# Layer 0's cross-attention in one pass with a running maximum, and TensorE multiplying zeros in the waits of the small stages

## The edit

- The first pass of layer 0 is gone. While TensorE scores and weighs chunk c it also forms, for chunk c+1, 32 rough score blocks (32 contraction rows, 448 columns, the matmuls marked m) from the keys already projected; VectorE reduces each from PSUM by itself. A running maximum is kept, and its negative is spread to the extra query row of each chunk: GpSimd or VectorE multiplies the identity by the maxima, four matmuls (R) sum it, ScalarE copies the rows.
- What was summed so far is rescaled once a chunk: exp of the fall of the maximum (ScalarE), four matmuls (F), a copy, and a VectorE product on the PSUM accumulator.
- The value tiles are copied out of PSUM by ScalarE instead of VectorE. The order of the work within a chunk is the list LIST (S scores of the next tile, W weighing, K keys, V values, L the test whether clipping is needed); all K, m, V, R, F, L share three PSUM banks in turn.
- The mask is halved five times on GpSimd before it is reduced; the sum of the absolute FFN weights and the thresholds move from the first pass to the last chunk, and so does the start of the ternary rounding on GpSimd.
- Layer 1's pass for the maxima: 4 instead of 14 warming matmuls ahead of it, its first group is split before the queries are copied, and the row of its maxima is handed over in two halves after 12 matmuls of zeros.
- In nearly every wait of the small stages TensorE multiplies zeros: 4 to 95 matmuls of 256 bf16 columns into a bank that nobody reads.

```diff
 NSUP = NCH // 2
-WARM_UP = 14
+WARM_UP = 4
+TURN_WARM = 12
 UNIT = 2 * P
...
+LIST = [["K0", "F", "K1", "S", "K2", "K3", "W", "m", "m", "m", "V0", "V1", "m", "m", "V2", "V3", "m", "m"]]
+LIST += [["S", "m", "m", "m", "W", "m", "m"]] * 5
+LIST += [["W", "R0", "R1", "V4", "V5", "V6", "R2", "R3", "L", "", "", "S"]]
+UNITS = 2 * H
+
+
...
+def use_bank(n):
+    return 5 + n % BANKS
...
+def unit_of(m):
+
+    t, r, e, n = m // 16, m % 4, m // 4 % 2, m // 8 % 2
+    return t, r, e, n, 8 * t + 2 * r + e
...
+            def spread_max(c):
+
+                sp.wait_ge(S["e0_top"], 4 * c + 4)
+                carry_wait()
+                sp.wait_ge(S["e0_nm"], 16 * c)
+                sp.dma_start(rows_d, qs[96:97, :].bitcast(F32)).then_inc(S["e0_row_out"], 16)
+                sp.wait_ge(S["e0_row_out"], 16 * c + 16)
+                carry_wait()
+                sp.wait_ge(S["e0_ok"], HALVES * c)
+                load(nm[:, :], rows_d.partition_broadcast(P).rearrange("p o n -> p (o n)"), "e0_nm")
+
...
+            def spread_half(c, b):
+
+                pool.wait_ge(S["e0_chain"], 8 * c + 3)
+                pool.wait_ge(S["e0_row"], 4 * c)
+                carry_waits()
+                nc.gpsimd.tensor_tensor(dm[:, :, :, :].rearrange("p k j q -> p (k j) q"),
+                                        ident.unsqueeze(1).to_broadcast([P, 8, T]),
+                                        mr[:, b, 0:8].bitcast(F32).unsqueeze(2).to_broadcast([P, 8, T]), ALU.mult
+                                        ).then_inc(S["e0_dm_half"], 1)
...
-            def above_base(s, h):
-
-                at = unit_bank(FULL if s < NSUP - 1 else LAST, "above", h)
-                act.wait_ge(S["m0_head"], UNITS * s + 2 * h + 1 + UNITS)
-                act.wait_ge(S["m0_red"], H * s + h - SLOTS + 1 + H)
-                nc.scalar.activation(stage[:, h % SLOTS], ps[:, at:at + 2, 0:NB], ACT.Relu
-                                     ).then_inc(S["m0_staged"], 1)
...
+            def value_tile(c, b, t):
+
+                act.wait_ge(S["e0_vproj"], TPC * c + t + 1)
+                nc.scalar.copy(v17_v[:, b, t, :, 0:D0],
+                               ps[:, bank_of("V", t), 0:C].rearrange("p (h d) -> p h d", h=H)).then_inc(S["e0_v"], 1)
+
+            def max_row(c, i):
+
+                act.wait_ge(S["e0_row"], 4 * c + i + 1)
+                nc.scalar.copy(qs[96:P, 512 * i:512 * i + 512], ps[96:P, bank_of("R", i), :]).then_inc(S["e0_top"], 1)
+
+            def fall_spread(c):
+
+                act.wait_ge(S["e0_fall"], c + 1)
+                act.wait_ge(S["e0_factor"], c)
+                nc.scalar.activation(fb, fall[:, :].unsqueeze(2).to_broadcast([P, H, 32]), ACT.Exp
+                                     ).then_inc(S["e0_spread"], 1)
+
+            def factor_copy(c):
+
+                act.wait_ge(S["e0_factor"], c + 1)
+                act.wait_ge(S["e0_scaled"], c)
...
+            def group_split(g, b):
+
+                act.wait_ge(S["m1_raw"], 32 * GROUP * (g + 1))
+                act.wait_ge(S["m1_head"], H * g + H)
+                nc.scalar.copy(cg[:, b, 0, :], raw_flat[:, 0:GK])
+                nc.scalar.copy(cg[0:64, b, 1, :], rb[0:64, :]).then_inc(S["m1_split"], 1)
+
+            with act.If(ngroups > 0):
+                group_split(0, 0)
...
-            def head_max(s, buf, h, order=FULL):
-
-                at = unit_bank(order, "base", h)
-                dve.wait_ge(S["m0_head"], UNITS * s + 2 * h + 2 + UNITS)
-                dve.wait_ge(S["m0_staged"], H * s + h + 1 + H)
-                V.memset(pause2[:, h % 2:h % 2 + 1], 0.0)
-                nc.vector.tensor_tensor_reduce(
-                    out=stage[:, h % SLOTS], in0=ps[:, at:at + 2, 0:NB], in1=stage[:, h % SLOTS],
-                    scale=1.0, scalar=-3.0e38, op0=ALU.add, op1=ALU.max,
-                    accum_out=cm2[:, buf, h:h + 1]).then_inc(S["m0_red"], 1)
...
+            def unit_max(c, m, n):
+
+                h, half = unit_of(m)[4], unit_of(m)[3]
+                if m % 16 == 0:
+                    dve.wait_ge(S["e0_chain"], 8 * c)
+                dve.wait_ge(S["e0_head"], UNITS * c + m + 1)
+                V.tensor_reduce(cu2[:, h, half:half + 1], ps[:, use_bank(n), 0:NB], AX_X, ALU.max
+                                ).then_inc(S["e0_red"], 1)
+
+            def half_maxima(c, b, z):
+
+                part = slice(8 * z, 8 * z + 8)
+                done = 8 * c + 3 * z
+                dve.wait_ge(S["e0_red"], UNITS * c + 16 * z + 16)
+                V.tensor_tensor(cm[:, part], cu2[:, part, 0], cu2[:, part, 1], ALU.max).then_inc(S["e0_chain"], 1)
+                dve.wait_ge(S["e0_chain"], done + 1)
+                V.tensor_tensor(mx[:, part], mx[:, part], cm[:, part], ALU.max).then_inc(S["e0_chain"], 1)
+                dve.wait_ge(S["e0_chain"], done + 2)
+                V.tensor_scalar(mr[:, b, part], mx[:, part], CLAMP, -CLAMP, ALU.min, ALU.max
+                                ).then_inc(S["e0_chain"], 1)
+                if z == 0:
+                    return
+                dve.wait_ge(S["e0_chain"], done + 3)
+                dve.wait_ge(S["e0_row"], 4 * c + 2 * z)
+                V.tensor_tensor(dm[:, :, :, :].rearrange("p k j q -> p (k j) q"),
+                                ident.unsqueeze(1).to_broadcast([P, 8, T]),
+                                mr[:, b, part].bitcast(F32).unsqueeze(2).to_broadcast([P, 8, T]), ALU.mult
+                                ).then_inc(S["e0_dm"], 1)
+
+            def after_maxima(c, b):
+
+                done = 8 * c + 6
+                V.tensor_reduce(peak[:, :], mr[:, b, :].bitcast(F32), AX_X, ALU.max, apply_absolute_value=True
+                                ).then_inc(S["e0_chain"], 1)
+                dve.wait_ge(S["e0_spread"], c)
+                V.tensor_tensor(fall[:, :], mr[:, 1 - b, :].bitcast(F32), mr[:, b, :].bitcast(F32), ALU.subtract
+                                ).then_inc(S["e0_fall"], 1)
+                dve.wait_ge(S["e0_chain"], done + 1)
+                dve.wait_ge(S["e0_flag"], c)
+                V.tensor_scalar(large[:, :], peak[:, :], 0.9 * CLAMP, None, ALU.is_ge).then_inc(S["e0_chain"], 1)
+                dve.wait_ge(S["e0_chain"], done + 2)
+                dve.sem_inc(S["e0_large"], 1)
+
...
+            def rescale(c):
+
+                dve.wait_ge(S["e0_factor_sb"], c + 1)
+                dve.wait_ge(S["e0_pv"], HALVES * c + 14)
+                V.tensor_tensor(ps[:, 4, :], ps[:, 4, :], fs, ALU.mult).then_inc(S["e0_scaled"], 1)
...
+                    if c == NCH - 1 and t == 0:
+                        dve.wait_ge(S["ld_ffw"], 32)
+                        for k in range(2):
+                            V.tensor_reduce(wsum[:, k:k + 1], ffw[:, 2048 * k:2048 * k + 2048], AX_X, ALU.add,
+                                            apply_absolute_value=True).then_inc(S["wsum"], 1)
...
+            def keep_busy(b, n):
+
+                for _ in range(n):
+                    mm(ps[:, b, 0:2 * T], zero[:, 0:P], zero[:, 0:2 * T], start=True, stop=True)
...
-            def project_max0(s, e, t, at):
-
-                if t == 0:
-                    pe.wait_ge(S[f"m0_ct{e}"], 32 * (s + 1))
-                for n in range(2):
-                    dst = ps[:, at + n, 0:NB]
-                    mm(dst, wk0[:, W_AH, t * P:(t + 1) * P], ct[:, e, X_AH, n * NB:(n + 1) * NB],
-                       start=True, stop=False)
-                    last = mm(dst, wk0[:, W_BH, t * P:(t + 1) * P], ct[:, e, X_B, n * NB:(n + 1) * NB],
-                              start=False, stop=True)
-                last.then_inc(S["m0_proj"], 1)
-
-            def head_scores(s, buf, kind, h, at):
-                t = h // 8
-                if h % 8 == 0 and kind == "above":
-                    pe.wait_ge(S["m0_keys"], 2 * s + t + 1)
-                    pe.wait_ge(S["m0_diff"], 2 * s + t + 3)
-                for n in range(2):
-                    last = mm(ps[:, at + n, 0:NB], qn[:, h, :],
-                              kn[buf][:, 1 if kind == "above" else 0, t, n * NB:(n + 1) * NB],
-                              start=True, stop=True)
-                last.then_inc(S["m0_head"], 1)
...
+            def unit_scores(c, m, n):
+
+                t, r, e, half, h = unit_of(m)
+                if m % 16 == 0:
+                    pe.wait_ge(S["e0_khi"], 4 * c + 2 * t + 2)
+                part = slice(32 * r, 32 * r + 32)
+                mm(ps[:, use_bank(n), 0:NB], qp[part, t, e, :], khl[part, 0, t, half * NB:(half + 1) * NB],
+                   start=True, stop=True).then_inc(S["e0_head"], 1)
+
+            def minus_max_row(c, i, n):
+
+                if i // 2 == 0:
+                    pe.wait_ge(S["e0_dm_half"], c + 1)
+                else:
+                    pe.wait_ge(S["e0_dm"], c + 1)
+                mm(ps[:, use_bank(n), :], nsel[:, :], dm[:, i % 2, :, :].rearrange("p j q -> p (j q)"),
+                   start=True, stop=True).then_inc(S["e0_row"], 1)
+
```

(215 more changed lines are left out.)

664 lines of the change are left out of this document (253 added, 411 removed).

## The computation

```python
# layer 0 cross-attention; x is layer-normed first
q = (x @ Wq + bq)            # 128 x 256, 16 heads of 16
k = (ctx @ Wk + bk)          # 12544 x 256
v = (ctx @ Wv + bv)
attn = clip(q @ k.T * 16 ** -0.5, -10000.0, 10000.0)
attn = softmax(attn)         # over 12544 keys, with each row's maximum taken off
x = x + (attn @ v) @ Wo + bo
# then, each on 128 rows: x += gated attention(layernorm(x)), x += ternary MLP(layernorm(x)),
# layer 1: x += masked cross-attention(layernorm(x), ctx)   # 16 heads of 64, masked units of 256 keys skipped
#          x += attention(layernorm(x)), x += quantized linear(layernorm(x))
```

## The kernel as it stood

| | |
|---|---|
| Time, median of 3 runs | 990.12 us (989.29 to 990.26) |
| Time of the profiled execution | 990.59 us |
| Span of its profile | 988.8 us |
| Mean granted TensorE clock | 0.944 |
| PE busy | 855.5 us (87%) |
| VectorE busy | 506.8 us (51%) |
| ScalarE busy | 475.2 us (48%) |
| GpSimd busy | 195.1 us (20%) |

### Its profile

How to read it: one execution, slowest core, us unless ns; L and a number is a source line. 1 busy time by engine, 2 the same in 40 slices (tenths; PEclk the granted TensorE clock), 3 DMA queues, 4 the chain that set the end, 5 groups by cost and what they waited for, 6 DMA issues and landing times.

```text
span 988.8 us, 20914 instructions
## 1 busy us (share of the span) xinstructions
PE 855.5 (87%) x7266; PEld 647.7 (66%) x7269; DVE 506.8 (51%) x954; ACT 475.2 (48%) x526; POOL 195.1 (20%) x230
## 2 busy tenths in 40 slices
PE   2899989779999999999999885799599999999745
PEld 1666656557777777777776664655378888788523
DVE  4799877822122222222224202389467877887372
ACT  1677777546667666666665562310033323333121
POOL 3100002031111001111115900224012232221000
PEclk9999999979999999999999895999799999999875
DMA  8562221516656655555565512320000000000000
GB/s 224 116 201 62 56 56 38 112 38 151 151 114 146 140 132 132 132 132 130 134 144 111 113 47 83 123 76 12 1 13 18 18 13 17 18 15 10 0 1 6
DMA packets 44952, 79.94 MB, mean 81 GB/s; under 512 B 11825, under 2 KB 26866, under 8 KB 44786
## 3 DMA queue, kind: packets, MB, share of 16 engines
q1 hardware_dynamic: 41778, 69.83, 29.4%
q0 software_dynamic: 3136, 9.64, 3.7%
HBM read 39.98 MB, written 0.13 MB: 41 GB/s over the span
## 4 chain that ended last, share of the span: by engine, by line
PE 54%; issue 15%; SPq 10%; DMA 8%; DVE 7%; ACT 4%; DVEq 1%; POOL 0%; ACTq 0%; POOLq 0%
SPq L313 10%; PE ps L1580 9%; PE ps L1303 7%; DMA ks<-khl 7%; PE ps L1365 6%; PE ps L1588 5%; PE ps L1377 4%; PE ps L1601 4%; PE ps L1346 4%; PE ps L1581 2%; DVE ks L835 1%; PE ps L1356 1%; DMA bk<-in_bk 1%; ACT pr L569 1%; PE ps L1558 1%
## 5 line engine op out<-in xcount | busy, mean ns | idle before, releaser
L621 ACT ACTIVATE pr<-ps 128x1024 f32<-128x1024 f32 x196 | 200.0, 1026 | 128.0 <-DVEq L1007 127.9
L1365 PE MATMUL ps<-qs,ks 128*128 128x256 f32 x784 | 147.1, 311 | 17.8 <-DMA ks<-khl 13.2
L1365 PEld LDWEIGHTS ps<-qs,ks 128*128 128x128 f32 x784 | 106.9, 192 | 60.4 <-issue 35.0
L1303 PE MATMUL ps<-ks 128*128 128x448 f32 x448 | 119.3, 394 | 16.1 <-DVE ks L835 5.1
L1377 PE MATMUL ps<-pr,v 128*17 128x128 f32 x3136 | 124.9, 277 | 0.2 <-ACT pr L621 0.2
L846 DVE CUSTOM_DVE_ANT_0 pr<-ps,pr 128x896 f32<-128x896 f32 x112 | 118.8, 1087 | 6.0 <-issue 4.3
L569 ACT ACTIVATE pr<-ps 128x896 f32<-128x896 f32 x112 | 101.6, 918 | 39.6 <-PE ps L1303 36.0
L886 DVE SCALAR_TENSOR_TENSOR khl<-ps,bk,khl 128x448 fp32r<-128x448 f32 x52 | 35.6, 684 | 151.7 <-ACT khl L595 151.7
L1303 PEld LDWEIGHTS ps<-ks 128*128 128x128 f32 x448 | 77.6, 192 | 53.1 <-DVE cm L846 28.0
L1580 PE MATMUL ps<-ks,ct 128*128 128x512 f32 x352 | 98.1, 400 | 2.7 <-issue 2.4
L948 DVE COPY v<-ps 128x256 f32<-128x256 f32 x91 | 38.6, 425 | 115.1 <-PE ps L1356 115.1
(11 more groups left out here) (264 smaller groups left out, 1070.4 us busy)
## 6 DMA issues: line engine op xcount, KB each, us to landing
ks<-khl SPq DMA_DIRECT2D x168, 224.0 KB, 4.8
ct<-in_ctxT POOLq DMA_DIRECT2D x14, 448.0 KB, 4.1
raw<-in_ctxT SPq DMA_DIRECT2D x14, 448.0 KB, 3.7
raw<-in_ctxT SPq DMA_DIRECT2D x28, 224.0 KB, 4.2
ct<-in_ctxT POOLq DMA_DIRECT2D x14, 224.0 KB, 4.5
ffw<-in_mask_q SPq DMA_DIRECT2D x1, 1568.0 KB, 14.1
raw<-in_ctxT SPq DMA_DIRECT2D x12, 128.0 KB, 2.2
raw<-in_ctxT SPq DMA_DIRECT2D x22, 64.0 KB, 1.8
```

Of the source, the lines that this page charges most:

```text
L621: nc.scalar.activation(pr[:, (HALVES * b + u) % 4, :], bank(2 * (u % 2), 2), ACT.Exp).then_inc(S["e0_exp"], 1)
L1303: last = mm(ps[:, at + n, 0:NB], qn[:, h, :], kn[buf][:, 1 if kind == "above" else 0, t, n * NB:(n + 1) * NB], start=True, stop=True)
L1365: last = mm(ps[:, 2 * z + k // 2, (k % 2) * 256:(k % 2) * 256 + 256], ks_v[:, b, gg, t * P:(t + 1) * P], qs[:, gg * 256:gg * 256 + 256], s ...
```

## Timing with the edit

Change in run time: -7.2%.

The kernel after the change takes 920.08 us (median of 4 runs, 912.83 to 920.64) against 989.7 us: a ratio of 0.928, with a 95% interval of 0.923 to 0.933. It is about 70 us faster. The profiled execution took 919.66 us with a span of 917.8 us.

What follows compares the result with a forecast made beforehand. It took VectorE to bound the old first pass and TensorE the new chunks. Gains of 45 us in layer 0, 14 in small stages and 4 in layer 1, less about 3, gave 930 us, between 903 and 960.

Steps and rivals of the forecast that it cites:

- The prediction's terms: Whole kernel: layer 0 gains 45 us, small stages 14, layer 1's shorter openings 4; late ternary weights give about 3 back.
- the old first pass ran at VectorE's pace: Layer 0's first pass, 164 us of its own: VectorE, busy 130 us there, was said to set its pace.
- 35 us from the rows of single matmuls: Overlapped chunk of layer 0: 25.1 us of existing blocks, 7.0 rough blocks, 1.5 row and factor matmuls, 1.5 handing over.
- the price of a key matmul: Rough score blocks in layer 0's chunks: 0.22 us for each of 32, adding 7.0 us a chunk.
- VectorE was taken to follow closely: Layer 0's chunks: VectorE needs 20 us for reductions, some 27 us in all, without setting the pace.
- the row, factor and test matmuls with the handing over: Layer 0's chunk: about 1.5 us for row and factor matmuls, another 1.5 us for handing over the maximum.
- The end of layer 0: First chunk prepared some 27 us from about 38, thirteen periods, last chunk about 17: end near 540 us, not 586.
- The small stages: Small stages at full clock: work about 9 and 12 us shorter, of which 14 us were counted as gain.
- ternary weights that come late: MLP after layer 0: late thresholds may make it wait for the ternary weights, about 3 us lost.
- Layer 1's openings: Openings of layer 1's passes: made shorter by the change, a gain of 4 us.
- The way to the other side: Layer 0: VectorE and TensorE wait through three banks, chunk 40 us, loss 20 us, about 1000 us total; slower: chance 0.05.

## Looking back

### Why the prediction was right in its direction and near in its size

**The main cause.** The change makes the kernel 70 us faster (0.928, 0.923 to 0.933) because layer 0's first pass, a stretch of 164 us of its own, became 8 us more per chunk of a pass that TensorE bounds. The period of a chunk rose from 26.6 to 34.55 us, over 13 overlapping chunks: 105 us in the place of 164. (The scores of the first chunk begin 10 us later than the old first pass did, at 58.9 us and not at 49, and what follows the thirteen periods is 10 us shorter.) Layer 0 ended at 528.9 us and not at 588.0. That is 59 us of the 71 us between the two profiled spans. The other 12 us are the net gain of the small stages and of layer 1's openings.

The prediction's terms made 60 us of gain. Layer 0 gave 14 us more than they had and layer 1's openings 3.5 us more, the small stages 6 us less, so it is in part luck that the total is nearer than its parts. It also said that the old first pass ran at VectorE's pace. VectorE was busy 130 of the 164 us and TensorE 139, and 42% of the chain through that stretch lies on TensorE's score matmuls; which of the two set the pace was not tested, and no term of the sum rests on it.

**The chunk.** The prediction built 35 us from the rows of single matmuls, and 34.55 us was measured. Within the sum the terms missed and nearly cancelled. It charged each of the 32 rough blocks 0.22 us, the price of a key matmul of as many columns on 128 rows, 7.0 us in all. Read from start to start they took 8.0 us a chunk, and only 6.0 us with VectorE's reductions halved. So two steps failed there. A block by itself is cheaper than it was priced. And VectorE was taken to follow closely, and its waits were counted at nothing; but halving the columns that it reduces took 1.8 us from each chunk: TensorE does wait for it through the three shared banks. Scores, weighing, keys and values took 24.3 us where the prediction had 25.1, as weighing, in longer rows, took 7.0 us for its 7.8, and the row, factor and test matmuls with the handing over took 2.3 us for its 3.0.

**Why a block is cheap.** The blocks come in groups of two or three between other matmuls, and neighbouring blocks use different groups of 32 contraction rows and overlap. With VectorE's reductions halved, the blocks of a group began within 0.01 us of each other in 132 of the 143 groups of eleven chunks; each lasted 0.47 us, and such a group as a rule cost 0.40 us until the next matmul, whether it had two blocks or three. With the reductions halved and the blocks only put in another order, so that four in a row use the same 32 rows, the period rose from 32.72 to 34.85 us and the time from 894 to 918 us. In the same rows the blocks of a group began 0.20 to 0.31 us apart. Cutting the columns of the blocks by half as well took only 0.9 us from the period of 32.72 us, far from the 3.5 us that a price by columns for every block would give: a group costs its columns once, 0.30 us with 224 columns and 0.40 us with 448. The Trainium skill, "TensorE: Matmul & The Clock Gate", in "Why this matters for your kernels", says that matmuls on 32 rows placed in distinct row groups run concurrently, and that a single one takes as long as one on 128 rows. By that rule, the trace agrees in both halves: in distinct row groups the blocks begin together, and in the same one they begin 0.20 to 0.31 us apart, about the 0.22 us of a key matmul on 128 rows. The page's measured speedup is 3.07 for four tiles; here three blocks cost 0.40 us where three key matmuls cost 0.66, 1.7 times less. From 448 to 224 columns a group lost 0.10 us, so about 0.2 us of its 0.40 does not go by columns. What that part is made of was not settled.

**The end of layer 0.** The step of the prediction that was mis-sized most is this one: it had 45 us and 59 were measured. The scores of the first chunk began at 58.9 us where it had 65 (6 us), and that by two misses against each other: the chunk's own preparation started at 19.6 us and not at 38, and took 39 us and not 27. Thirteen periods took 450.7 us for its 455 (4 us). The last chunk took 19.3 us for its 17 (2 us the other way). Its own terms sum to 537 us, which it rounded up to 540 (3 us), it took 586 us for the end before, which was 588.0 (2 us), and it counted the 46 us between as 45 (1 us).

**The small stages.** The prediction had them 14 us shorter by the clock, less 3 us for ternary weights that come late. Together they became 4.9 us shorter, and all of it at the end: 62.0 to 57.0 us there, 54.9 to 55.1 us between the layers. The zeros are worth 4.4 us of that: with them left out, the stretch ahead of layer 1 grew by 1.6 us and the last stages by 2.8. Between layer 0 and the MLP they raise the granted clock from 0.61 to 1.00 and gain nothing (25.9 us without, 26.0 us with them), because GpSimd ends that stretch: it rounds the FFN weights from 520 to 554 us and only then has time for the layer norm's power. With a quarter of the rounding left out the stretch took 23.2 us at a clock of 1.00, still no less than the 22.9 us of the kernel before at 0.58. The step that failed is the one that turned PE's busy time at a low clock into time on the chain: of the 21 us it worked out it counted 14, and the zeros gave 4.4. Another 2.3 us of the last stages were there without zeros, where some of the matmuls happened to run at the full clock. The late rounding cost more than the 3 us forecast: by the run that left out a quarter of it, 2.7 us in its stretch and 1.4 us in the MLP behind it, whose first matmuls ran at the low clock after the wait.

**Layer 1's openings.** The prediction had 4 us. The first pass took 2.5 us less and the turn behind it 5.0, 7.5 us in all. (Of the stretch ahead of them, 2.5 us shorter, the zeros account for 1.6.) It did not see the loops. After its last group, the third in both kernels, VectorE walks through the rounds that are skipped; the traces show only register and branch instructions there. The loop that leaves them out in quarters takes 3.1 us for that where the loop of seven double rounds took 5.9:

```profile
708.97 0.18 DVE L922 TENSOR_SCALAR mx<-mx 128x16 f32<-128x16 f32 x1 [5.90 <-issue]
```

```profile
647.29 0.17 DVE L1047 TENSOR_SCALAR mx<-mx 128x16 f32<-128x16 f32 x1 [3.11 <-issue]
```

The first line is of the kernel before, the second of the kernel after; the figure in brackets is VectorE's idle time before its first step with the finished maxima. The turn itself fell from 8.9 to 3.9 us: the zeros gave 2.0 us of that, and the rest, 3 us, came with the row handed over in halves, which was not tested by itself. At the end of layer 1's second pass TensorE is idle for 5.8 us, before and after the change. A loop with skipped rounds stands there too, but that it is the cause was not shown.

**The way to the other side.** The slower case needed chunks of 40 us, with VectorE and TensorE waiting for each other. Such waits exist, but halving VectorE's reductions gave back only 1.8 us of a chunk of 34.55.

### What to carry to other kernels

A pass that only prepares a number for the next one costs its whole stretch; folded into a pass whose bounding engine has cheap slots for it, it costs the slots. Price a small matmul by what stands beside it: blocks on 32 rows are cheap only while their neighbours use other rows, and their order is worth as much as halving another engine's work. Before giving a stage a faster clock, look which engine ends its waits; and look for the time that an engine spends in loop rounds that do nothing.

### What the runs showed of the hardware

- With VectorE's reductions halved, two or three 32-row blocks of 448 columns on different groups of rows began within 0.01 us of each other and cost 0.40 us together (0.30 us with 224 columns). With four in a row on the same rows they began 0.20 to 0.31 us apart, two took 0.60 us where they had taken 0.40, and the chunk took 2.1 us more.
- TensorE's clock can be low although it is busy. In the profiled run of the kernel after, the first chunk's rough blocks show PE busy 14.5 of the 15 us from 35 to 50 us, and the granted clock there was 0.50, the lower level of 1.2 GHz. A block lasted 0.74 us there, and 0.47 us at the full clock. In the run with the halved reductions the trace has no record of the clock before 53 us, for which the profile prints 1.00; but a block lasted 0.74 us there as well, so the clock was low. In the kernel after, the low clock cost little at this place, as VectorE paced the blocks: in the run without zeros they started 0.53 us apart both at 0.47 us each and, after the clock fell at 41 us, at 0.74 us each.
